# Output products spread over steps 2 to 26, merges at 29 and 30, and one place of the latent outputs doubled

### What does this kernel compute?

```python
xn = _layernorm(x)
q = (rms_norm(xn @ wq_a.T, q_norm_w) @ wq_b.T).reshape(b, s, 32, 128 + 64)   # rope on the last 64
kv_c, k_pe = xn @ wkv_a.T  # split 64 / 64, rope on k_pe
kv_up = (rms_norm(kv_c, kv_norm_w) @ wkv_b.T).reshape(b, s, 32, 128 + 128)   # k_nope, v
scores = (q_nope . k_nope + q_pe . k_pe) / sqrt(192)                         # causal mask
out = softmax(scores) @ v
s = out.reshape(b, s, 32 * 128) @ wo.T
g = silu(xn @ W_base.T + b_base + routed low-rank part)
x = x + s * g
```

### What was edited?

The output products of an iteration all run in the next one, at steps 2, 5, 6, 10, 13, 18, 21 and 26, and the two merges follow them at steps 29 and 30. Product 0 waits for the second merge to be drained. The drain after the last iteration has eight products. Because product 7 now reads its latents as late as step 26, while the latent output of pair 0 and sequence 1 is written in step 21, that one place has a second copy for every other iteration, in the memory of the transposed inputs xTh and xTl, which is free after iteration 0.

```diff
-    if s in OUT_STEPS and (it or s >= SPI - 2):
-        out.append(("out", NT * (it if s >= SPI - 2 else it - 1) + OUT_STEPS.index(s)))
+    if s in OUT_STEPS and it:
+        out.append(("out", NT * (it - 1) + OUT_STEPS.index(s)))
...
-OUT_STEPS = [30, 2, 5, 6, 10, 13, 16, 18]
-M_STEPS = [21, 25]
+OUT_STEPS = [2, 5, 6, 10, 13, 18, 21, 26]
+M_STEPS = [29, 30]
...
-DRAIN = [("out", NT * (NI - 1) + t) for t in range(1, NT)]
+DRAIN = [("out", NT * (NI - 1) + t) for t in range(NT)]
...
+        def latent_slot(ob):
+
+            pair, b = ob // B, ob % B
+            j = pair % GP
+            if j == 0 and b == 1 and pair // GP % 2:
+                return OTh2, OTl2
+            c = slice(b * S, (b + 1) * S)
+            return OTh[:, j, c], OTl[:, j, c]
...
+        OTh2, OTl2 = xTh[:, 0, 0:S], xTl[:, 0, 0:S]
...
                 dst = ring_slot(it, ("out", ot))
+                if t == 0:
+                    pe.wait_ge(s_drained, W(it, DR["M", GP * g + GP - 1], DPI))
                 if t % NQ == 0:
                     pe.wait_ge(s_o, W(it, OPI * (g + 1) - 1 + t // NQ, OPI))
                 n = 0
                 for j in range(GP):
                     for a, b in three:
-                        mm = pe.matmul(dst[:, :], (OTh, OTl)[a][:, j, t * P:(t + 1) * P], (Mh, Ml)[b][:, j, :],
+                        src = latent_slot((GP * g + j) * B + t // NQ)[a]
+                        mm = pe.matmul(dst[:, :], src[:, t % NQ * P:(t % NQ + 1) * P], (Mh, Ml)[b][:, j, :],
                                        start=(n == 0), stop=(n == 3 * GP - 1))
...
-                act.activation(OTh[:, (ob // B) % GP, (ob % B) * S:(ob % B + 1) * S], oBank[:, :], ACT.Copy)\
-                   .then_inc(s_oh, 1)
+                act.activation(latent_slot(ob)[0], oBank[:, :], ACT.Copy).then_inc(s_oh, 1)
...
-                j, c = (ob // B) % GP, slice((ob % B) * S, (ob % B + 1) * S)
-                dve.tensor_tensor(OTl[:, j, c], oBank[:, :], OTh[:, j, c].bitcast(f32), ALU.subtract)\
-                   .then_inc(s_o, 1)
+                high, low = latent_slot(ob)
+                dve.tensor_tensor(low, oBank[:, :], high.bitcast(f32), ALU.subtract).then_inc(s_o, 1)
...
-                apply_gate(j)
-                if j == 2:
+                if j >= 1:
+                    apply_gate(j - 1)
+                if j == 3:
```

### Where does the old version spend its time?

One profiled execution on the slowest core, in us unless ns is written; L12 is line 12 of the kernel. 1 busy time (PEld: TensorE's weight loads), 2 busy tenths in 40 slices (PEclk: granted clock), 3 DMA queues, 4 the chain that ended last, 5 costly groups with the idle time before them and its releaser, 6 DMA issues. The chain is left out here.

```text
span 544.4 us, 10244 instructions
## 1 busy us (share of the span) xinstructions
PE 477.8 (88%) x3088; PEld 376.7 (69%) x3088; DVE 427.9 (79%) x1350; ACT 385.2 (71%) x1049; POOL 371.6 (68%) x316
## 2 busy tenths in 40 slices
PE   3878979997999799979997999799979997999681
PEld 3767756765887678657865887588758875887461
DVE  5897787568888787878787788778887788688885
ACT  3552287466888787888788788877886788688740
POOL 0644747437688858785887688767876777687067
PEclk9999899998999899999999999999999999799797
DMA  7540046536879787879777977787859766877564
GB/s 292 180 114 26 2 95 139 115 72 134 193 129 150 145 180 125 148 142 195 137 142 145 194 137 146 138 189 143 151 120 203 133 124 113 174 130 123 104 195 154
DMA packets 197701, 77.17 MB, mean 142 GB/s; under 512 B 172816, under 2 KB 189840, under 8 KB 197520
## 3 DMA queue, kind: packets, MB, share of 16 engines
q1 hardware_dynamic: 197216, 75.54, 67.8%
q10 hardware_dynamic: 432, 1.00, 0.5%
HBM read 24.60 MB, written 2.10 MB: 49 GB/s over the span
## 5 line engine op out<-in xcount | busy, mean ns | idle before, releaser
L684 ACT ACTIVATE probsHL<-bank,rinv 128x128 f16<-128x128 f32 (+3 forms) x256 | 135.2, 528 | 65.0 <-ACT bank L673 50.4
L1062 DVE SCALAR_TENSOR_TENSOR probsHL<-bank,rinv,probsHL 128x128 f16<-128x128 f32 (+3 forms) x256 | 139.7, 546 | 40.2 <-ACT probsHL L684 38.9
L818 POOL TENSOR_TENSOR ql<-q,qh 128x512 fp32r<-128x512 f32 x64 | 82.7, 1293 | 96.2 <-ACT qh L667 96.1
L1054 DVE CUSTOM_DVE_ANT_0 bank<-bank,mask 128x128 f32<-128x128 f32 (+3 forms) x256 | 125.6, 491 | 25.7 <-PE bank L507 25.7
L673 ACT ACTIVATE bank<-bank,nmax 128x128 f32<-128x128 f32 (+3 forms) x256 | 128.5, 502 | 8.0 <-DVE nmax L1054 7.4
L507 PE MATMUL bank<-kTh,qh 128*128 128x128 f32 (+3 forms) x256 | 94.1, 368 | 7.4 <-DVE probsHL L1062 6.6
L792 POOL TENSOR_TENSOR q<-q,CQ 64x512 f32<-64x512 f32 x60 | 76.8, 1279 | 17.3 <-DMA qs<-q 12.0
L507 PE MATMUL bank<-kTl,qh 128*128 128x128 f32 (+3 forms) x256 | 83.9, 328 | 0.0
L507 PE MATMUL bank<-kTh,ql 128*128 128x128 f32 (+3 forms) x256 | 83.6, 327 | 0.0
L795 POOL TENSOR_TENSOR q<-q,qs 64x512 f32<-64x512 f32 x60 | 77.0, 1283 | 4.7
L793 POOL TENSOR_TENSOR qs<-qs,SQ 64x512 f32<-64x512 f32 x60 | 77.0, 1284 | 0.0
(11 more groups left out here) (122 smaller groups left out, 868.7 us busy)
## 6 DMA issues: line engine op xcount, KB each, us to landing
Wbuf<-in_wp SPq DMA_DIRECT2D x64, 144.0 KB, 3.1
qs<-q SPq DMA_DIRECT2D x120, 64.0 KB, 2.5
Wbuf<-in_wp SPq DMA_DIRECT2D x64, 112.0 KB, 3.0
xin<-in_x SPq DMA_DIRECT2D x8, 256.0 KB, 5.4
probsT<-probsHL SPq DMA_TRANSPOSE x128, 4.0
Wbuf<-in_x SPq DMA_DIRECT2D x1, 2048.0 KB, 10.8
out<-acc SPq DMA_DIRECT2D x8, 256.0 KB, 2.0
Wbuf<-in_wb SPq DMA_DIRECT2D x1, 1024.0 KB, 8.4
```

Source lines behind the costliest of these rows:

```text
L684: act.activation(PN[n // 2 % 4][:, f:f + w], sBank[n % NS][:, 0:w], ACT.Identity, scale=rinv[:, n // 2 % 4, n % 2:n % 2 + 1]).then_inc(s_p ...
L818: pool.tensor_tensor(ql[u % 4][:, :], q32[u % AHEAD][:, :], qh[u % 4][:, :].bitcast(f32), ALU.subtract)\
L1054: dve.tensor_tensor_reduce(sBank[n % NS][:, 0:w], sBank[n % NS][:, 0:w], mask[:, S - w:S], 1.0, -MASKED, ALU.add, ALU.min, nmax[:, n % 8:n ...
L1062: dve.scalar_tensor_tensor(out=dst[:, f + w:f + 2 * w], in0=sBank[n % NS][:, 0:w], scalar=rinv[:, n // 2 % 4, n % 2:n % 2 + 1], in1=dst[:, ...
```

### What were the times without the change?

| | before |
|---|---|
| median of 3 runs | 545.88 us (544.63 to 547.28) |
| profiled execution, its own time | 546.18 us |
| its span | 544.4 us |
| mean granted TensorE clock | 0.961 of full |
| TensorE matmuls | 477.8 us, 88% |
| TensorE weight loads | 376.7 us, 69% |
| VectorE | 427.9 us, 79% |
| ScalarE | 385.2 us, 71% |
| GpSimd | 371.6 us, 68% |
| DMA, mean rate | 142 GB/s |
| first and last high-by-high output product start | 130.4 and 532.1 us |

### What happened to the run time?

The kernel now needs 0.61% more time.

The changed kernel takes 548.98 us (median of ten runs, 546.64 to 552.43) against 545.79 us: 1.0061 times the time before, with a 95% interval of 1.0033 to 1.0089. It is slower by about 3 us, where 532 us was forecast. The profiled execution, 552.43 us with a span of 550.6 us, is the slowest of the ten; its span is 6.2 us over that of before, so sizes read from this one trace are on the high side.

The account below looks back on a forecast made before the run. The prediction took TensorE to bound the loop. From 545.9 us it subtracted 15.5 us for returned waits and clock and added 1.5 us for the end, giving about 532 us, with a range of 522 to 542 us.

Parts of the forecast that it names:

- That TensorE bounds the loop and lost time waiting for the low latents: In the loop, TensorE is busy 88% of the span and waits 20.7 us for low latents, mostly at step 30.
- The clock that should come back: After the idle gap at step 30, TensorE runs at 1.2 GHz; at most 1.7 us per iteration can return.
- About half to be paid again: Of 28 us over seven iterations, about half goes to score-tile waits and low-clock stretches, leaving 14 to 16 us.
- The strongest way to end slower: Weight loads in the next iteration's first steps delay probability transposes, 0.8 us net per iteration, about 551 us; slower: 0.06.
- The end: In the drain, reload of x waits for last merge behind two sigmoids, one product more: 1 to 2 us.

### Why was the prediction wrong?

**The main cause.** The merges moved to steps 29 and 30 took the reloads of their weights with them, eight transfers of 144 KB in steps 2 to 6 of the next iteration. They hold up the swap of a query's rotary rows, a transfer which the same sync engine issues behind them (4.6 us after the copy that it needs, 0.8 us before the change), and fill the DMA engines. GpSimd's rotation of that query, which needs the swap, starts up to 4.5 us late, and TensorE stops for 1.2 to 3.6 us at the scores of step 17 in every iteration. With these loads alone spaced out (one a step, in steps 9 to 12 and 18 to 21), the changed kernel took 538.5 us in place of 549.0 us, and is faster than the kernel before (0.988 times, 0.982 to 0.994). With the loads alone moved to steps 2 to 6 in the kernel before, that kernel took 551.7 us in place of 545.3 us.

**That TensorE bounds the loop and lost time waiting for the low latents: right.** The 20.7 us of waits are gone, and with the loads spaced the seven iterations from the first step 29 to the last took 375.8 us against 386.5 us before. Even so only 10.7 us came back, under the 14 to 16 us of the forecast: the spaced loads still held a transpose of probabilities back, 3.5 us in one iteration, and TensorE waited 13.7 us for such transposes.

**The clock that should come back: it hardly did.** The forecast gave 1.7 us of low clock per iteration to the gap at step 30 and let it return in part. The mean granted clock of the traced executions went from 0.961 to 0.955; over all executions its median is 0.960 before and 0.963 after. The gap moved, and the lower level with it. Before, the stretch from step 29 to step 5 was under 0.9 in six of seven iterations and the stretch from 13 to 21 was at 1.00 in all; after, the first is so in one and the second in five. Between steps 13 and 21 of one iteration the clock was 0.89 with a stop of 1.97 us; with the loads cut to an eighth of their bytes, and a stop of 0.4 us there, it stayed at 1.00.

**"About half to be paid again": this is the step that failed.** The sum took 28 us as the most that could return and halved it, by a look at the waits of TensorE alone. What was paid again was all of it: the seven iterations went from 386.5 to 390.4 us, and took 386.8 us in another trace of the same loop, where the forecast had them 14 to 16 us shorter. The sum asked which engine TensorE would meet next, and not what else follows the table of steps. The scores, where the forecast looked for the new wait, did get it (19.0 us for 6.6 us), but the late one was GpSimd behind a transfer, not VectorE: the low half of a query was ready at 329.24 us, and the scores that use it started at 329.76 us.

**The strongest way to end slower: named, but with too small a chance.** It had the weight loads in the first steps delay the transposes, and every iteration wait some 0.8 us more than it saves, for about 551 us, with a chance of 0.06 for any slower outcome. An iteration became 0.55 us longer (55.77 against 55.22 us), and the kernel took 549.0 us. The right transfers were named with the wrong victim: TensorE's waits for transposes come to 2.5 us in the whole run, while the stretch behind the late swap of step 7 is 2 to 3 us longer in each iteration. The sync engine's own timeline was not read. Between 309.47 and 320.44 us it is issuing for 10.47 of 10.97 us, and in the kernel before it already issues for 6.05 of 6.30 us from 310.58 to 316.88 us: two swaps of two transfers each, and two transposes.

**The end: right in kind, but put at a third of its size.** The forecast put 1 to 2 us on the later merge and the extra product in the drain, the output products behind the last iteration. From the last mark of step 29 to the end it took 33.9 us against 29.0 us, 4.9 us more. The first product of the drain started 6.05 us later (522.90 against 516.85 us), after a wait of 6.33 us for the last merge's low half, and took 2.90 us at a granted clock of 0.50 where it took 1.45 us at 1.00. With nothing but ScalarE's first two sigmoids put behind that merge, the wait was 4.0 us, the end took 30.6 us, and the kernel 545.3 us in place of 549.0 us. The chain of waits that ends last no longer goes through the reload of x, but through TensorE's products and VectorE's additions, so the wait and the extra product now count; how the 4.9 us divide between them was not measured.

**The wait for the drained merge.** Two merges in neighbouring steps take both of the banks through which merges, queries and output products go, and the query of step 31 waited 12.0 us in seven iterations. It looks like a cost of the change to be had back, but with the merges at 28 and 30 it was gone and the kernel still took 548.1 us: a merge now waited for VectorE to add the output product of step 26, 9.3 us in six waits.

With the loads spaced and the sigmoids later, the kernel took 536.4 us (0.984 times, 0.981 to 0.988), within the range that was forecast for the change as it stood. Open is how much of the 13.7 us of waits for transposes another place for the loads would give back.

### What carries over to other kernels?

When work moves in a schedule, list everything that takes its place from the same table, transfers above all, and lay it against the queue that issues them: here the lines that cost the time stand in no hunk of the diff. Read the issuing engine's timeline before a move, and count how many microseconds of a stretch it is already issuing. Compare the moment at which a transfer's data are ready with the moment at which it goes out: here one swap that went out late delayed GpSimd and, behind it, TensorE. A wait that moves with the work around it is worth only what the next wait leaves over: 12.0 us of waits gone at one place were worth 0.9 us here.

### What did the runs show of the hardware?

- A plain transfer of the loop mostly takes the sync engine 0.5 to 0.6 us to issue, and 1.1 us or more in about a quarter of the rows (1.07 and 1.13 us above), and a transpose 1.2 us or more. In a loop of 55 us this engine was all but full for stretches of 11 us, which I had not expected of an engine that computes nothing.
- The same late swap landed 1.3 us sooner when the loads ahead of it carried an eighth of the bytes, with their number unchanged: 1.6 against 2.9 us from the end of issue to its user, at a DMA share of 0.63 against 1.00.
- A stop of 0.4 us in the stretch 13 to 21 left the granted clock at 1.00, one of 1.97 us in the like stretch of another kernel went with 0.89, so that the longer stop cost more than its length. The length of the stop alone does not settle it: in another trace of the same loop a stop of 1.63 us went with 0.89 and one of 1.90 us with 1.00.
